# A decoder kernel on one core: the prologue and the first body written out in another order

**Profiler page.** The page is one execution under the profiler, slowest core; times in us unless marked ns, Lnnn a source line. Parts: engine busy times, 40 slices in busy tenths (PEclk is TensorE's granted clock), DMA queues, the critical chain, the costliest instruction groups (busy, mean ns, idle before and its releaser), DMA issues.

```text
span 424.8 us, 6646 instructions
## 1 busy us (share of the span) xinstructions
PE 322.5 (76%) x2532; PEld 204.8 (48%) x2550; DVE 269.0 (63%) x500; ACT 140.1 (33%) x219; POOL 100.6 (24%) x122
## 2 busy tenths in 40 slices
PE   2717965297448979969978869999783969979787
PEld 2604633163322335558733335886231737636676
DVE  3458745517977377885783686957567645452755
ACT  1020340223215742313156532212771133345121
POOL 4640221321431021235220210344002011200322
PEclk9956895779786998989999997999999689999999
DMA  7074834300564000049230000332000020000000
GB/s 223 6 192 124 332 74 139 102 2 1 150 173 101 5 5 2 3 133 235 55 100 4 5 0 2 116 111 69 33 2 0 9 94 2 2 27 2 0 14 13
DMA packets 29291, 28.27 MB, mean 67 GB/s; under 512 B 5740, under 2 KB 26444, under 8 KB 29260
## 3 DMA queue, kind: packets, MB, share of 16 engines
q1 hardware_dynamic: 27244, 27.27, 22.4%
q10 hardware_dynamic: 2016, 0.58, 0.6%
HBM read 13.63 MB, written 1.34 MB: 35 GB/s over the span
## 4 chain that ended last, share of the span: by engine, by line
PE 52%; DVE 18%; issue 11%; ACT 7%; SPq 4%; POOL 4%; DMA 3%; DVEq 0%; POOLq 0%
PE ps L871 13%; DVE max L1607 7%; PE ps L905 6%; PE ps L793 5%; ACT prob L1145 4%; SPq L415 4%; PE ps L575 4%; PE ps L732 3%; PE ps L771 3%; PE ps L610 2%; PE ps L586 2%; PE ps L647 2%; PE ps L606 2%; PE ps L634 1%; PE ps L814 1%
## 5 line engine op out<-in xcount | busy, mean ns | idle before, releaser
L1607 DVE TENSOR_REDUCE max<-ps 128x4 f32<-128x1024 f32 x64 | 76.9, 1220 | 28.2 <-PE ps L732 28.2
L1145 ACT ACTIVATE prob<-ps 128x1024 f32<-128x1024 f32 x64 | 63.7, 1027 | 45.3 <-PE ps L771 45.0
L871 PE MATMUL ps<-xn1T,w_sb 128*128 128x256 f32 (+1 forms) x360 | 74.6, 355 | 5.2 <-DVE u L1660 4.8
L871 PEld LDWEIGHTS ps<-xn1T,w_sb 128*128 128x128 f32 x360 | 60.8, 199 | 15.7 <-DVE u L1660 6.4
L1354 POOL TENSOR_TENSOR u_times_u<-u 128x256 f32<-128x256 f32 (+1 forms) x45 | 29.1, 648 | 106.1 <-DVE u L1660 63.2
L905 PE MATMUL ps<-w_sb,hT 128*128 128x256 f32 x144 | 39.8, 395 | 5.2 <-DVE hT L1669 5.2
L793 PE MATMUL ps<-prob,v 128*32 128x256 f32 x512 | 39.5, 397 | 3.1 <-ACT prob L1145 2.8
L1125 ACT ACTIVATE prob<-ps 128x512 f32<-128x512 f32 x32 | 19.0, 598 | 53.8 <-PE ps L634 53.8
L1546 DVE TENSOR_REDUCE max<-ps 128x4 f32<-128x512 f32 x32 | 21.7, 690 | 23.1 <-PE ps L610 22.8
L1181 ACT ACTIVATE tanh_u<-u 128x256 f32<-128x256 f32 (+1 forms) x45 | 16.7, 372 | 48.5 <-DVE u L1660 44.0
L1660 DVE TENSOR_TENSOR u<-ps,g_bc 128x512 f32<-128x512 f32 (+1 forms) x40 | 23.2, 580 | 13.2 <-PE ps L871 9.7
(11 more groups left out here) (128 smaller groups left out, 480.9 us busy)
## 6 DMA issues: line engine op xcount, KB each, us to landing
stack_q<-parts SPq DMA_DIRECT2D x24, 128.0 KB, 2.5
stack_k<-parts SPq DMA_DIRECT2D x24, 128.0 KB, 2.4
g_bc<-d_gates SPq DMA_DIRECT2D x12, 256.0 KB, 3.9
w_sb<-in_w SPq DMA_DIRECT2D x3, 768.0 KB, 6.3
stack_0k<-parts SPq DMA_DIRECT2D x12, 128.0 KB, 2.7
stack_0q<-parts SPq DMA_DIRECT2D x12, 128.0 KB, 2.5
stack_1k<-parts SPq DMA_DIRECT2D x12, 128.0 KB, 2.5
stack_1q<-parts SPq DMA_DIRECT2D x12, 128.0 KB, 3.3
```

What stands on the lines that cost most here:

```text
L871: mm = pe.matmul(ps[:, banks_of(i, batches).up[n % 2], D * w + cols.start:D * w + cols.stop], w13_sb[:, e, k, w, :], xn3T[:, k, cols], sta ...
L1145: act.activation(prob[:, 2 * (u % 4):2 * (u % 4) + 2, :], ps[:, bank:bank + 2, :], ACT.Exp).then_inc(exp2, 1)
L1607: v.tensor_reduce(max2[:, a].rearrange("p t (j u) -> p j t u", j=2)[:, :, :, u], ps[:, bank:bank + 2, :].rearrange("p j (t s) -> p j t s", ...
```

**Starting point.**

- runs (median, lowest, highest): 427.0, 426.0, 430.69 us
- profiled execution: 426.57 us, span 424.8 us, mean granted TensorE clock 0.903
- busy: TensorE, VectorE, ScalarE, GpSimd: 322.5, 269.0, 140.1, 100.6 us
- prologue, to the first exponential score of pair 1: 0 to 83.26 us
- body 0, from there to the first one of pair 2: 83.26 to 157.50 us
- bodies 1 and 2 and the ending: 157.50 to 424.8 us

**Reference program.**

```python
x = x + attn(layernorm(x))     # 16 heads of 16; rotary q, k; causal, sliding window; softmax
x = x + xattn(layernorm(x), ctx, mask, mask)   # keys and values from ctx; softmax over 256 columns
x = x + ffn(layernorm(x))      # 8 experts, the best 2 per token, and one shared expert
...
dot = einsum('bhdt,bhds->bhts', q, k) / sqrt(8)
mask = target_mask[:, :, :, None] * source_mask[:, :, None, :]
dot = mask * dot - (1.0 - mask) * 1e6
amap = softmax(dot) * mask
out = einsum('bhts,bhds->bhdt', amap, v)
```

**Patch.** All of it lies in the prologue and in what was `body(0)`; both are now written out on each engine, and the table `LATE` is gone.

- **Two self stacks at the start.** Pair 1's self stack lies in the second cross stack (`stack2[1]`), which isn't used before pair 1's cross attention. Pairs 0, 2 and 3 use the self stack proper. Pair 1's scores for maxima go to the PSUM banks 2, 3, 0 and 7 in turn instead of two.
- **The first split by halves.** For pair 0, q and k are cast and subtracted apart (GpSimd for q, VectorE for k). Nine of the twelve DMAs are on SyncE's queue, three on ScalarE's.
- **Order.** The turn and the projections of pair 1 come ahead of pair 0's maxima; cross keys and values of pairs 0 and 1 after the maxima of the self pair, while their DMA runs; pair 1's maxima follow pair 0's exponentials without a wait for its stack; the row maxima of pairs 0 and 1 go by ScalarE's queue. Cross scores of pair 0 start in the third step of pair 1's exponentials. Then come the first batch's exponentials and the second batch's maxima by the table `FIRST_JOBS`, which gives for each score the bank pair and what must have read it, with pair 1's output and query projections between them.
- **DMAs.** `d_mrow` is laid out by sequence: four stores instead of 16, and `cross_mask_rows` is eight DMAs of 64 KB instead of four of 128 KB, in all four pairs. The expert weights come in three parts, at three places of SyncE's order. In SyncE's order, pair 2's self stack now comes behind the first row maxima of pair 0's cross attention, and context, masks, x, the query rows and the last expert weights come before the second ones.

The diff, cut to its core (GpSimd's order, VectorE's up to pair 0's normalisation, the mask stores, the banks and the smaller waits are left out):

```diff
+FIRST_STEPS = ((), (), (0, 1), (2,), (3,), (4,), (5,), (6,), (7,))
+FIRST_JOBS = (("max", 0, 1, ("max", 8)), ("max", 1, 2, None), ("max", 2, 1, ("max", 9)), ("out", 0, 0, None),
+              ("exp", 0, 0, None), ("max", 3, 2, ("max", 10)), ("exp", 1, 1, ("max", 11)), ("max", 4, 2, ("max", 12)),
+              ("exp", 2, 0, ("exp", 1)), ("query", 0, 0, None), ("max", 5, 2, ("max", 13)), ("exp", 3, 1, ("exp", 2)),
+              ("max", 6, 2, ("max", 14)), ("exp", 4, 0, ("exp", 3)), ("max", 7, 2, ("max", 15)),
+              ("exp", 5, 1, ("exp", 4)), ("exp", 6, 0, ("exp", 5)), ("turn", 0, 0, None), ("exp", 7, 1, ("exp", 6)))
+FIRST_BANKS = (2, 3, 0, 7)
 LEAD = ((0, 1), (2,), (3,), (), (4,), (5,), (6,), (), (7,))
-LATE = ((), (), (), (0, 1), (), (2, 3), (4,), (5,), (6, 7))
...
+def self_bank(j, c):
+    return FIRST_BANKS[c % 4] if j == 1 else SELF_BANKS[c % 2]
+
...
         parts2 = sb("parts2", [P, 3, 2, D], BF16)
         stack2 = [[sb(f"stack2_{p}{n}", [P, U, 2, D], BF16) for n in "qk"] for p in range(2)]
+        stack1_second = [t[:].rearrange("p u a t -> p (u a) t") for t in stack2[1]]
+        stack1 = (stack1_own, stack1_second, stack1_own, stack1_own)
         v2t = sb("v2t", [P, 4, P])
...
-        d_mrow = nc.dram_tensor("d_mrow", [2, PAIRS, 2, 2, HD2, 2, D], BF16).ap()
+        d_mrow = nc.dram_tensor("d_mrow", [2, B, 2, 2, HD2, D], BF16).ap()
 
...
             def self_part(j, c):
-                sp.wait_ge((high1, mid1, parts1_ready)[c], j + 1)
-                if c == 0 and j > 0:
-                    sp.wait_ge(scores_b1, 8 * j)
+                sp.wait_ge((high1, mid1, parts1_ready)[c], j)
+                if c == 0 and j > 1:
+                    sp.wait_ge(scores_b1, 8 * (1, 3)[j - 2])
                 for n in range(2):
                     for slot in HOLDS[n][c]:
-                        sp.dma_start(stack1[n][slot:MAX_ROW:STEP1], parts1[:, c, n, :]).then_inc(stack1_ld, 16)
+                        sp.dma_start(stack1[j][n][slot:MAX_ROW:STEP1], parts1[:, c, n, :]).then_inc(stack1_ld, 16)
+
+            def first_part(n, c):
+                sp.wait_ge((first_high, first_mid, first_low)[c][n], 1)
+                for slot in HOLDS[n][c]:
+                    sp.dma_start(stack1[0][n][slot:MAX_ROW:STEP1], parts1[:, c, n, :]).then_inc(stack1_ld, 16)
...
             def cross_mask_rows(i):
                 for n in range(2):
                     for s in range(2):
-                        rows = d_mrow[n, i, s].rearrange("j d a t -> (j d) (a t)").rearrange("r (o n) -> r o n", o=1)
-                        sp.dma_start(stack2[i % 2][n][MASK_SLOTS[s]::STEP2].rearrange("r u a t -> r u (a t)"),
-                                     rows.broadcast_to([2 * HD2, U, 2 * D])).then_inc(mask2_ld[i % 2], 16)
+                        for a in range(2):
+                            rows = d_mrow[n, 2 * i + a, s].rearrange("j (d o) t -> (j d) o t", o=1)
+                            sp.dma_start(stack2[i % 2][n][MASK_SLOTS[s]::STEP2, :, a, :],
+                                         rows.broadcast_to([2 * HD2, U, D])).then_inc(mask2_ld[i % 2], 16)
 
...
+            first_part(0, 1)
+            first_part(1, 1)
+            first_part(0, 2)
+            first_part(1, 2)
+            sp.dma_start(wout_sb[:], wout.rearrange("(k p) n -> p k n", p=P)).then_inc(ld_wout, 16)
             for c in range(3):
-                self_part(0, c)
-            for c in range(3):
-                cross_part(0, 1, c)
-            sp.dma_start(wout_sb[:], wout.rearrange("(k p) n -> p k n", p=P)).then_inc(ld_wout, 16)
+                self_part(1, c)
             sp.wait_ge(v2_proj, 1)
             load_ctx(1)
             load_masks(1)
-            self_max(0)
-            for e in range(0, E + 1, 3):
-                load_experts(e, e + 3)
             mask_rows_store()
             for c in range(3):
-                self_part(1, c)
-            sp.wait_ge(mrow_st, 16 * 16)
+                cross_part(0, 1, c)
+            load_experts(0, 3)
+            sp.wait_ge(mrow_st, 16 * 4)
             cross_mask_rows(0)
+            sp.wait_ge(x1_ready, 1)
+            load_x(2)
             for c in range(3):
                 cross_part(0, 0, c)
-            sp.wait_ge(x1_ready, 1)
-            load_x(2)
-            self_max(1)
-            body(0, False, True, True)
+            load_experts(3, 6)
+            cross_max(0, 0)
+            for c in range(3):
+                self_part(2, c)
+            sp.wait_ge(scores_b1, 16)
+            cross_mask_rows(1)
+            for c in range(3):
+                cross_part(1, 1, c)
+            load_ctx(2)
+            load_masks(2)
+            sp.wait_ge(x1_ready, 2)
+            load_x(3)
+            for c in range(3):
+                cross_part(1, 0, c)
+            load_experts(6, 9)
+            cross_max(0, 1)
+            self_max(2)
             for i in range(1, PAIRS - 2):
                 body(i, True, True, True)
...
-            pe.wait_ge(consts, 2)
-            cross_project_keys(0)
-            cross_project_values(0)
-            pe.wait_ge(fills1, 3)
-            for c in range(8):
-                self_max_scores(0, c)
-            self_turn_max(0)
             self_turn(1)
             self_project_v(1)
             for n in range(2):
                 self_project(1, n)
+            pe.wait_ge(consts, 2)
+            for c in range(8):
+                self_max_scores(0, c)
+            self_turn_max(0)
+            cross_project_keys(0)
+            cross_project_values(0)
...
-            self_project_out(0)
             for c in range(4):
                 self_max_scores(1, c)
-            cross_project(0)
+            self_project_out(0)
             for c in range(4, 8):
                 self_max_scores(1, c)
+            cross_project(0)
             self_turn_max(1)
-            body(0, False, True, True)
+            cross_project_keys(1)
+            cross_project_values(1)
+            self_turn(2)
+            for step in range(9):
+                if step < 8:
+                    self_exp_scores(1, step, (MISC,))
+                if step > 0:
+                    self_values(1, step - 1)
+                for u in FIRST_STEPS[step]:
+                    cross_max_scores(0, 0, u, u % 2)
+                if step == 1:
+                    self_project_v(2)
+                if step == 2:
+                    self_project(2, 0)
+                if step == 4:
+                    self_project(2, 1)
+                if step == 6:
+                    self_place(1, 0)
+            self_place(1, 1)
+            cross_turn_max(0, 0)
+            for kind, u, pair, free in FIRST_JOBS:
+                if kind == "exp":
+                    cross_exp_scores(0, 0, u, pair, free)
+                    if u >= 2:
+                        cross_values(0, 0, (u - 2) // 2, u % 2)
+                elif kind == "max":
+                    cross_max_scores(0, 1, u, pair, free)
+                elif kind == "out":
+                    self_project_out(1)
+                elif kind == "query":
+                    cross_project(1)
+                else:
+                    cross_turn_max(0, 1)
+            for t in range(2):
...
-            self_high(0)
-            self_values_copy(0)
-            self_mid(0)
+            for n in range(2):
+                first_high_part(n)
+            self_tokens(1)
+            for n in range(2):
+                first_mid_part(n)
+            act.wait_ge(first_high[1], 1)
+            for slot in HOLDS[1][0]:
+                act.dma_start(stack1[0][1][slot:MAX_ROW:STEP1], parts1[:, 0, 1, :]).then_inc(stack1_ld, 16)
+            for j in range(2):
+                self_values_copy(j)
...
+            self_high(1)
...
-            self_tokens(1)
-            self_values_copy(1)
+            self_max_row(0)
             for c in range(8):
...
+                if c == 1:
+                    cross_high(0, 1)
+                if c == 3:
+                    cross_mid(0, 1)
...
-            self_high(1)
-            self_mid(1)
...
-            body(0, False, True, True)
+            self_max_row(1)
+            self_tokens(2)
+            for c in range(8):
+                self_exponential(1, c, (MISC,))
+                if c == 1:
+                    cross_high(1, 1)
+                if c == 2:
+                    self_values_copy(2)
+                if c == 3:
+                    cross_mid(1, 1)
+                if c == 4:
+                    self_out(1, 0)
+            self_out(1, 1)
+            self_high(2)
+            turn_max(0, 0)
+            self_mid(2)
+            for kind, u, pair, free in FIRST_JOBS:
+                if kind == "exp":
+                    exponential(0, 0, u, pair)
+                    if u == 2:
+                        cross_high(1, 0)
+                    if u == 4:
+                        cross_mid(1, 0)
+                elif kind == "turn":
+                    turn_max(0, 1)
```

(31 more changed lines are left out.)

320 lines of the change are left out of this document (191 added, 129 removed).

**Forecast.** No single bound: a chain passing from SyncE's queue to TensorE and VectorE. A gain of 14.0 us at the first cross split shrinks to 7.9 at pair 1's body: 426.57 - 7.9 = 418.7, forecast 419; 411 to 426 holds 8 in 10.

**After the run.** The kernel now needs 1.5% less time.

The changed kernel took **423.57 us** in the median of 20 runs (416.62 to 427.24), the kernel before 428.11 beside it. The ratio is **0.985, with a 95% interval of 0.981 to 0.989**: faster, by 1.5%, and by less than the 8 us that I forecast. It compares only those runs of either kernel that lie within 1.5% of that kernel's fastest; the two medians over all runs give 0.989. The profiled execution took 422.43 us with a span of 420.6, against 426.57 and 424.8 before.

What follows compares the result with a forecast made beforehand.

Steps and rivals of the forecast that it cites:

- new waits: Rival: engines with little slack bring further delays that eat the rest of the gain, 422 to 431 us; chance 0.25.
- the forecast's own: The prediction's main case, 413 to 422 us, around the summed 418.7; chance 0.62.
- A: Split of pair 0's maxima: done at 37.6 us, before 38.80, bounds 35.7 and 38.8; late projections leave little gain.
- B: Start of pair 0's exponentials: 42.0 us, before 48.2; cross keys and values just fit the wait for row maxima.
- C: Pair 0's attention normalised: 57.3 us, before 61.8; same work, plus 1.0 for a low clock and 0.7 for casts.
- E: Start of pair 1's exponentials: 73.4 us, 9.9 earlier, as the 4.43 wait for the second self stack goes.
- T: First cross maxima split: 99.5 us, 14.0 earlier, with VectorE's 16.88 of work and 2.1 for its waits on TensorE.
- S: Start of the second cross batch: 131.5 us, 32.0 after the first cross split, before 27.9; SyncE's longer queue cuts the gain.
- the rest: From the start of pair 1's body to the end: taken as unchanged, extra mask rows adding nothing in later bodies.
- Batch to body: Second cross batch to pair 1's body: 16.1 us as before plus 2.0 for a clock restart; body at 149.6, 7.9 earlier.
- The low clock: Rival: TensorE stays at 1.2 GHz in pair 1's exponentials, making the kernel slower, 432 us; chance 0.07.
- The queue doesn't bind: Rival at the second batch: mask halves cost 0.31, weights hold up nothing, batch at 2.4 GHz; 409 to 413 us; chance 0.06.

**Why the prediction was right, and where its sizes were off.**

The direction and the range held, and the mechanism did in the main; the gain was 4.1 us in the profiled execution and not 7.9. That execution's 422.43 and the median, 423.57, lie in the band that the prediction gave to new waits (422 to 431, with 0.25); 0.985 of 426.57 is 420.1, in the forecast's own (413 to 422). Step by step, each as the time since the step before (the last is the end of the 422.43):

| step | predicted | measured | off |
|---|---|---|---|
| A pair 0's maxima split | 37.6 | 39.05 | +1.45 |
| B its exponentials | 4.4 | 4.98 | +0.58 |
| C normalised | 15.3 | 14.77 | -0.53 |
| pair 1's maxima split | 10.8 | 10.70 | -0.10 |
| E its exponentials | 5.3 | 7.72 | +2.42 |
| T first cross split | 26.1 | 23.81 | -2.29 |
| S second batch | 32.0 | 32.63 | +0.63 |
| body of pair 1 | 18.1 | 18.87 | +0.77 |
| the rest | 269.07 | 269.90 | +0.83 |

The sum of the last column is the 3.8 by which 422.43 is over 418.7. B and E are taken at the first scores that the trace shows, some 0.2 late.

- **A.** "Four small operations of 0.2" was the mis-sized term: one of them met GpSimd's low part and took 2.09, so that the split took 2.75 in place of 0.8. The wait that I took from the projections was right (maxima from 29.3, predicted 29.8). My upper bound for A, 38.8, was too low; 42.5 was seen.
- **B.** The cross keys and values took 3.7, as summed (39.29 to 43.03), but the DMA of the row maxima landed later: TensorE stood 1.01 for it.
- **E** has the largest miss. The text said that x of pair 2 "comes within a microsecond of its need", and put that among the new waits rather than in the sum. It came 3.27 late. Issuing it earlier took the wait away, and gave back 1.5, not 3.27, as the row maxima are next.
- **T** made up for it, which is luck: neither miss has to do with the other. My allowance of 2.1 for VectorE's waits on TensorE and the 16.88 of the old stretch were too much: VectorE was busy 15.99 in 24.0 us, and its first cross maximum came 7.1 after E, as summed.
- **S** was summed right within 0.7, and nearly for the stated reason: eight mask rows in 5.06 us (0.63 each, taken as 0.62), ScalarE's stall of 7.19 (predicted some 9), the second rows issued 28.7 after the first split (27.7), and 4.0 from issue to score, where I took 4.3. The queue was free for them 27.7 after the split, just as summed. But the copy of the maxima came last, at 28.6 and not 27.4, so it was ScalarE's chain behind the cast and not the queue that released them. The runs showed how close the two are: changed alone, the one brought the batch 1.0 sooner and the other 1.8 later, and both together 6.8 sooner. The 4.0 was a short draw: in the other profiles with weights and queries just ahead it was 4.2 to 5.7.
- **Batch to body.** The 2.0 for a restart of the clock was 2.8. The profiles bear out its cause: it was 1.00 where TensorE's wait ahead of the batch was 0 to 0.6 us, 0.83 to 0.90 after 1.7 to 3.9, 0.79 after 8.4. Filling the wait with ten matmuls brought it back to 1.00.
- **The rest** is 0.8 longer than before. Between the profiles it went from 266 to 270 us (to the end of the span) without an order that I can see, so I give it no cause.

The rival of new waits was right in its mechanism for E, where it named x of pair 2. For A it was right only in that a wait which I had overlooked could add: it has GpSimd's work ahead of the cross keys, but nothing of VectorE being held up beside GpSimd. It was too small to carry the day. The low clock ahead of T did not come: 0.86 from 77 to 101. "The queue doesn't bind" fell with the profile: the mask halves took 0.63 each, the rows came 1.1 later after their issue behind weights and queries than ahead of them, and the batch ran at 0.83.

**What to carry to other kernels.**

When two chains end at the same place, sum both to their ends: the removal of one is worth only the distance to the other, and it can even cost time. A buffer that stood idle was the cure for a wait here: without it nothing was left of the gain. But what was moved past the freed wait (x behind weights and mask rows, and casts behind keys) became the next one. And small VectorE operations on the critical path should be priced with what GpSimd does beside them.

**What the runs showed of the hardware that was not expected.**

- A VectorE operation of 0.19 us in SBUF took 2.09 to 2.16 when it began just behind a GpSimd operation of 2.12 or its clearing. Where the code was the same, the split of pair 0's maxima took 0.85 to 4.75 us for this reason; with 2.2 us by which its start differed, it ended from 36.4 to 42.5.
- A wait of 1.68 us ahead of a dense stretch went with a granted clock of 0.83 in the next 18.87 us; with ten matmuls in its place that nothing reads it was 1.00 and 15.99.
- SyncE issued DMAs of 64 KB in 0.63 each, those of 128 KB in 0.62; halving them doubled the queue's time.
- Row maxima of 12 KB were used 2.9 us after their issue in four profiles, and 4.0 to 5.7 after it in eight where query rows and 1.1 MB of weights were issued just ahead of them.
